# Attention tail and mixture-of-experts stage of a decoder layer: two programs with lockstep and separate order, or one with an explicit interleaved order

### What does this kernel compute?

```python
x = x + attention(layernorm(x), Wq, Wk, Wv, Wo)            # 32 query heads, 8 key heads, causal
x = x + cross_attention(layernorm(x), ctx, ctx)            # 8 heads, (query - heads) projected
# feed-forward: layernorm(x) -> xf
scores = sigmoid(xf @ gate_w.T)                            # [1024, 16]
s = scores + expert_bias
# keep the 2 best of 4 groups (by group maximum), then the 4 best experts in them
w = scores[chosen] / sum(scores[chosen])
h = silu(xf @ w1[e]) * (xf @ w3[e])                        # inner width 176
y = sum over the 4 chosen e of  w_e * (h_e @ w2[e])
z = (silu(xf @ sw1) * (xf @ sw3)) @ sw2                    # shared expert, inner width 352
x = x + y + z
```

### Which lines change?

The two programs become one. After the pipelined steps (which now drain for 2 steps and not for 16) each engine follows an explicit list of what is left of attention, of the three norm groups and of weight preparation. Tiles 6 and 7 are the third norm group. The logits are computed transposed, 16 experts by 256 or 512 tokens with the gate as the stationary operand, copied to SBUF and transposed back. The shared expert's tiles are pipelined on TensorE (first matmuls of tile i, second ones of tile i-2, transposes of tile i-1), and fewer of them stand ahead of the lookup. The one-hot operands of the lookup are made by six wide VectorE instructions, where 48 small ones on VectorE and 16 on GpSimd were used. The preparation of low parts of experts 0 to 5 is done on VectorE at other places. Gathered rows have nine places, and GpSimd issues nine gathers ahead of the first scatter.

```diff
         self.blocks = self.W[:, part(NT * TOPK * NBC)].rearrange("p (t k b) -> p t k b", t=NT, k=TOPK)
-        self.groups = [range(0, 4), range(4, 6)]
+        self.groups = [range(0, 4), range(4, 6), range(6, 8)]
         self.s_var = k.sem("f_var")
...
+        xg = late("rows_in", [P, 3, D])
+        row_slots = [x[:, j, :] for x in (xg, xn_last, XQ) for j in range(x.shape[1])]
+        row_slots += [WX[:, 2 * j:2 * j + 2, :].rearrange("p a n -> p (a n)") for j in range(2)]
+        ring = len(row_slots)
...
+            def send(g):
+                tiles = com.groups[g]
+                sp.wait_ge(f_xn, tiles.stop)
+                sp.dma_start(tab[tiles.start * P:tiles.stop * P, :].rearrange("(t p) d -> p t d", p=P), xns[g]
+                             ).then_inc(com.s_tab, 16)
+
+            send(0)
+            send(1)
+            sp.wait_ge(x_norm, NT)
+            sp.wait_ge(f_glo, 1)
             for e in range(EARLY, 8):
                 expert(e)
-            sp.wait_ge(s_xn, 2)
-            sp.dma_start(tab[last_tiles.start * P:T, :].rearrange("(t p) d -> p t d", p=P), xn[:]
...
+            steps.run(pool, step)
+            power(0)
+            cross_power(*tile(NT - 2))
+            cross_probs(*tile(NT - 3))
+            cross_power(*tile(NT - 1))
+            cross_probs(*tile(NT - 2))
+            power(1)
+            cross_probs(*tile(NT - 1))
             nc.gpsimd.memset(sel[:, NT, :], 0.0)
             nc.gpsimd.memset(ones[:], 1.0)
+            pool.wait_ge(s_res, NT)
             for c in cum:
-                last = nc.gpsimd.memset(c[:, :, 0:8], 0.0)
-            last.then_inc(s_zero, 1)
-            for e in range(EARLY, POOL_LOW):
-                expert_low(nc.gpsimd, pool, com, e, com.s_wlo)
...
             def rows_in(b):
-                if b >= 3:
-                    pool.wait_ge(b_xT, b - 2)
+                if b >= ring:
+                    pool.wait_ge(b_xT, b - ring + 1)
                 nc.gpsimd.indirect_dma_start(
-                    out=xg[:, b % 3, :], out_offset=None, in_=tab,
-                    in_offset=bass.IndirectOffsetOnAxis(ap=src_i[:, 1, b:b + 1], axis=0)).then_inc(b_in[b % 3], 16)
+                    out=row_slots[b % ring], out_offset=None, in_=tab,
+                    in_offset=bass.IndirectOffsetOnAxis(ap=src_i[:, 1, b:b + 1], axis=0)).then_inc(b_in[b % ring], 16)
 
             def rows_out(b):
                 pool.wait_ge(b_y, b + 1)
@@ -1232,17 +907,140 @@
 
             pool.wait_ge(com.s_tab, 48)
             pool.wait_ge(s_src, 1)
-            for b in range(3):
+            for b in range(ring):
                 rows_in(b)
             pool.wait_ge(s_dst, 1)
-            for n in range(NB + 4):
-                if n + 3 < NB:
-                    rows_in(n + 3)
-                if n >= 4:
-                    rows_out(n - 4)
-
-        @blk.scalar
+            for b in range(NB):
+                rows_out(b)
+                if b + ring < NB:
+                    rows_in(b + ring)
...
+            def logits_T(h):
+                act.wait_ge(s_lT, 2 * h + 1)
+                nc.scalar.copy(lT[:, h * HALF:(h + 1) * HALF], ps_z[0:E, :]).then_inc(s_lcopy, 1)
+
...
+            normed_high(1)
+            cross_exp(*seven)
+            logits_T(0)
+            cross_probs_T(*seven)
+            shared_high(1)
+            expert_high(nc, act, com, 0)
+            expert_high(nc, act, com, 1)
+            normed_high(2)
+            logits_T(1)
+            act.wait_ge(s_logits, 1)
+            nc.scalar.activation(ex[:].rearrange("p t e -> p (t e)"), logits, ACT.Exp, scale=-1.0).then_inc(s_gexp, 1)
+
...
+            steps.run(dve, step)
+            four, five, six, seven = (tile(NT - n) for n in (4, 3, 2, 1))
+            out_low(*unit(NUN - 2))
+            difference(*four)
+            out_low(*unit(NUN - 1))
+            cross_shift(*five)
+            cross_mean(*six)
+            cross_residual(*four)
+            stats(0)
+            cross_var(*six)
+            cross_sums(*five)
+            cross_norm(*six)
+            residual(*unit(NUN - 1))
+            cross_mean(*seven)
+            apply(0)
+            cross_var(*seven)
+            difference(*five)
+            cross_shift(*six)
+            cross_norm(*seven)
+            cross_residual(*five)
+            dve.wait_ge(f_ghi, 1)
+            nc.vector.tensor_tensor(com.gw[1][:], gate, as_f32(com.gw[0][:]), ALU.subtract).then_inc(f_glo, 1)
+            cross_sums(*six)
+            normed_low(0)
+            stats(1)
+            difference(*six)
+            apply(1)
+            cross_shift(*seven)
+            cross_residual(*six)
+            normed_low(1)
+            cross_sums(*seven)
+            shared_low(0)
+            difference(*seven)
+            shared_low(1)
+            cross_residual(*seven)
+            stats(2)
+            dve.wait_ge(s_const, 32)
+            nc.vector.tensor_copy(tri[:], tri_f).then_inc(s_tri, 1)
+            apply(2)
+            weight_low(0)
+            normed_low(2)
 
             def z_gated(i):
                 dve.wait_ge(z_up, i + 1)
...
-
-            z_tile(1)
+            z_gated(0)
+            z_gated(1)
             for t in range(NT):
                 last = nc.vector.max(top[:, t, :], msk[:, t, :])
             then(last)
@@ -1380,7 +1348,7 @@
                                            left[:].rearrange("p t (g e) -> p (t g) e", g=GE), -0.1 * MASKED,
                                            bc(gsel[:].rearrange("p t g -> p (t g)"), 2, E // GE),
                                            ALU.is_ge, ALU.mult).then_inc(s_sel, 1)
-            z_tile(2)
+            z_low(0)
             dve.wait_ge(s_sel, 1)
             body = slice(8, 8 + E)
             then(nc.vector.tensor_copy(cum[0][:, :, body], sel[:, 0:NT, :]))
@@ -1389,8 +1357,6 @@
                 then(nc.vector.tensor_tensor(y[:, :, body], x[:, :, body], x[:, :, 8 - s:8 + E - s], ALU.add))
             then(nc.vector.tensor_tensor(rank[:], cum[0][:, :, body], sel[:, 0:NT, :], ALU.mult))
             then(nc.vector.tensor_tensor(oh[:], bc(rank[:], 2, TOPK), bc(bc(ranks, 1, NT), 3, E), ALU.is_equal))
-            z_tile(3)
-
             dve.wait_ge(s_counts, 1)
             then(nc.vector.tensor_tensor(over[:], bc(counts[:, NT, :], 2, T // P), bc(limits, 1, E), ALU.is_gt))
             then(nc.vector.tensor_reduce(nblk[:], over[:], AX.X, ALU.add))
@@ -1400,33 +1366,30 @@
             by_rank = tmp[:].rearrange("p (t k e) -> p t k e", t=NT, k=TOPK)
             then(nc.vector.tensor_tensor(by_rank, oh[:], bc(base[:], 2, TOPK), ALU.mult))
             then(nc.vector.tensor_reduce(place[:].rearrange("p (t k) -> p t k", t=NT), by_rank, AX.X, ALU.add))
+            z_tile(1)
             then(nc.vector.tensor_copy(place_i[:, 0, :], place[:]))
             then(nc.vector.tensor_scalar(place_i[:, 1, :], place_i[:, 0, :], P - 1, None, ALU.bitwise_and))
-            nc.vector.tensor_copy(lane[:], place_i[:, 1, :]).then_inc(s_lane, 1)
-            dve.wait_ge(s_lane, 1)
+            then(nc.vector.tensor_copy(lane[:], place_i[:, 1, :]))
             then(nc.vector.tensor_tensor(block_at[:], place[:], lane[:], ALU.subtract))
-            z_tile(4)
-            for t in range(NT):
-                for r in range(TOPK):
-                    j = t * TOPK + r
-                    last = nc.vector.tensor_scalar(com.blocks[:, t, r, :], first_slot, block_at[:, j:j + 1],
-                                                   token[:, j:j + 1], ALU.is_equal, ALU.mult)
-                if t < NT // 2:
-                    for r in range(TOPK):
-                        j = t * TOPK + r
-                        last = nc.vector.tensor_scalar(com.onehot[:, t, r, :], iota, lane[:, j:j + 1], None,
-                                                       ALU.is_equal)
-                last.then_inc(s_pair, 1)
-                if t == 3:
-                    z_tile(5)
-            z_tile(6)
-
-            dve.wait_ge(s_inv, 1)
+            pairs = NT * TOPK
+            hot = com.blocks.rearrange("p t k b -> p (t k) b")
+            at_lane = com.onehot.rearrange("p t k m -> p (t k) m")
+            then(nc.vector.tensor_tensor(hot, bc(first_slot, 1, pairs), bc(block_at[:], 2, NBC), ALU.is_equal))
+            then(nc.vector.tensor_tensor(hot, as_f32(hot), bc(token, 2, NBC), ALU.mult))
+            for c in range(NT // 2):
+                part = slice(2 * c * TOPK, 2 * (c + 1) * TOPK)
+                nc.vector.tensor_tensor(at_lane[:, part, :], bc(iota, 1, 2 * TOPK), bc(lane[:, part], 2, P),
+                                        ALU.is_equal).then_inc(s_pair, 1)
+                if c == 1:
+                    z_tile(2)
+            z_tile(3)
+
+            dve.wait_ge(s_inverse, 1)
             then(nc.vector.tensor_scalar(src_i[:, 0, :], inverse, 1.0, None, ALU.subtract))
```

(114 more changed lines are left out.)

### What does the profiler show before the change?

One profiled execution on the slowest core, in us unless ns is written; L12 is line 12 of the kernel. 1 busy time (PEld: TensorE's weight loads), 2 busy tenths in 40 slices (PEclk: granted clock), 3 DMA queues, 4 the chain that ended last, 5 costly groups with the idle time before them and its releaser, 6 DMA issues. The chain is left out here.

```text
span 498.6 us, 8538 instructions
## 1 busy us (share of the span) xinstructions
PE 406.6 (82%) x2537; PEld 358.0 (72%) x2537; DVE 351.7 (71%) x774; ACT 197.7 (40%) x465; POOL 227.9 (46%) x222
## 2 busy tenths in 40 slices
PE   1999996789999999999965696665888999899920
PEld 0788884679989889898844596654876887788810
DVE  6899996477788889879868637984875434443437
ACT  2211222334555555456465143310774444544410
POOL 4299993123223322133212104433487777777620
PEclk9999998999999999999986678887899999999975
DMA  4333204455524425100081330007523233323257
GB/s 137 126 128 87 60 26 103 107 127 133 114 65 104 97 62 114 39 11 12 1 299 54 95 154 1 0 1 300 196 64 90 94 107 96 78 71 84 67 184 237
DMA packets 39715, 48.92 MB, mean 98 GB/s; under 512 B 22172, under 2 KB 30751, under 8 KB 39424
## 3 DMA queue, kind: packets, MB, share of 16 engines
q1 hardware_dynamic: 35168, 38.10, 26.5%
q0 software_dynamic: 4512, 10.37, 7.1%
HBM read 29.57 MB, written 8.26 MB: 76 GB/s over the span
## 5 line engine op out<-in xcount | busy, mean ns | idle before, releaser
L722 POOL TENSOR_TENSOR probabilities<-probabilities,row_inv 128x512 f32<-128x512 f32 x32 | 33.4, 1044 | 112.7 <-DVE row_inv L862 112.7
L1222 POOL DMA_INDIRECT rows_in<-token_rows,row_source x47 | 49.8, 1059 | 33.4 <-issue 12.5
L1228 POOL DMA_INDIRECT expert_rows<-rows_out,row_target x47 | 50.2, 1067 | 16.7 <-issue 13.8
L743 ACT ACTIVATE probabilities<-probabilities 128x512 f32<-128x512 f32 x32 | 20.2, 632 | 64.6 <-DVE probabilities L854 64.6
L124 PE MATMUL ps_first<-experts,rows_T_hi 128*128 (+1 forms) x94 | 35.8, 381 | 10.7 <-issue 8.5
L124 PE MATMUL ps_y<-wo_hi,out_T_hi 128*128 128x256 f32 x128 | 40.3, 315 | 0.0
L125 PE MATMUL ps_y<-wo_lo,out_T_hi 128*128 128x256 f32 x128 | 36.1, 282 | 0.0
L126 PE MATMUL ps_y<-wo_hi,out_T_lo 128*128 128x256 f32 x128 | 36.0, 281 | 0.0
L943 PEld LDWEIGHTS ps_scores<-k_blocks,q_tile 128*128 128x128 f32 x256 | 34.6, 196 | 1.6
L965 PE MATMUL ps_outT<-probs_T,v_blocks 128*128 128x256 f32 x128 | 34.2, 390 | 1.3 <-DVE out_T_lo L832 1.3
L943 PE MATMUL ps_scores<-k_blocks,q_tile 128*128 128x128 f32 x256 | 34.6, 279 | 0.0
(11 more groups left out here) (249 smaller groups left out, 1257.8 us busy)
## 6 DMA issues: line engine op xcount, KB each, us to landing
expert_raw<-in_experts SPq DMA_DIRECT2D x16, 608.0 KB, 7.5
q_tile<-q_rotated SPq DMA_DIRECT2D x64, 128.0 KB, 2.3
ranked_rows<-expert_rows SPq DMA_DIRECT2D x4, 1024.0 KB, 6.7
w_raw<-in_wqk SPq DMA_DIRECT2D x10, 256.0 KB, 2.7
v<-in_wo SPq DMA_DIRECT2D x2, 1024.0 KB, 5.2
k_blocks<-k_rotated SPq DMA_DIRECT2D x64, 32.0 KB, 1.9
v_blocks<-v SPq DMA_DIRECT2D x32, 64.0 KB, 2.2
x<-in_x SPq DMA_DIRECT2D x4, 256.0 KB, 3.9
```

The lines of the kernel that those rows point to most:

```text
L722: nc.gpsimd.tensor_tensor(e, e, bc(ri[:, q % 4, :], 2, SEQ), ALU.mult).then_inc(s_norm, 1)
L743: nc.scalar.activation(EX[:, r % 4, :, :], EX[:, r % 4, :, :], ACT.Exp, scale=SCALE).then_inc(s_exp, 1)
L1222: nc.gpsimd.indirect_dma_start(out=xg[:, b % 3, :], out_offset=None, in_=tab, in_offset=bass.IndirectOffsetOnAxis(ap=src_i[:, 1, b:b + 1], ...
L1228: nc.gpsimd.indirect_dma_start(out=rows, out_offset=bass.IndirectOffsetOnAxis(ap=dst_i[:, b:b + 1], axis=0), in_=yb[:, b % 3, :], in_offse ...
```

### What were the times without the change?

| what | value |
|---|---|
| median time | 501.15 us |
| time of the profiled execution | 500.67 us |
| its span | 498.6 us |
| PE busy | 406.6 us (82%) |
| VectorE (DVE) busy | 351.7 us (71%) |
| ScalarE (ACT) busy | 197.7 us (40%) |
| GpSimd (POOL) busy | 227.9 us (46%) |
| mean granted TensorE clock | 0.926 of full speed |

### Did it help?

New time over old: 0.9658, so faster.

The kernel after the change takes 485.1 us (median of 4 runs, 482.69 to 485.83) where the kernel before takes 501.7 us (500.61 to 503.39): a ratio of 0.9658, with a 95% interval of 0.9613 to 0.9703. It is 16.6 us faster, and 10 us slower than forecast. The profiled execution took 485.83 us, its span is 484.0 us.

The account below looks back on a forecast made before the run. It took a serial stretch from the last attention residual to the first gather, then GpSimd's queue of a gather and a scatter per block, as bounds: 501 - 19 (earlier first gather) - 7 (early gathers) = 475 us, between 464 and 487 us.

Parts of the forecast that it names:

- the sum of 19: Up to the first gather: it starts about 19 us earlier, near 321 us instead of 339.66 us.
- The attention tail, forecast at 5 us: After the last attention residual: four weight splits of 1.4 us and their lockstep come off the path, about 5 us.
- From the norm to the routing, forecast at 6 us: Normed tiles to exponential, 12.5 us: six of eight tiles' logits are wide and done earlier, saving about 6 us.
- The routing, forecast at 8 of 42 us: Exponential to first gather: fewer shared tiles, wide instructions and an early start of three quarters of the lookup save about 8 us.
- that part may come back: Behind the lookup: shared-expert work there fills the first gather's 6.2 us and some more; no size given for the part returning.
- Nine places for gathered rows, forecast at 7 us: Pause before the first scatter: six more gathers take up to 8 us out of GpSimd's queue, counted as 7 us.
- TensorE, nine tenths busy, hold some of the gain back: Expert blocks: TensorE, busy some nine tenths, lets only part of the gathers' 8 us through; 7 us counted.
- the read-back and sum behind the last scatter stay as they are: After the last scatter at 476.53 us: read-back and sum unchanged, no gain counted.

### Why was the forecast right in direction and range, and 10 us too low?

The kernel gained 16 us, and by the traces most of it ahead of the expert blocks: their first matmul came at 348.42 us before, and at 333.21 and 335.91 us in two executions of the kernel after, 12.5 to 15.2 us earlier. The main cause is the order of TensorE's work: the expert logits of six tiles stand in the attention tail and not behind it, and part of the shared expert stands behind the routing's lookup (the matmuls that give the token numbers to gather) and not ahead of it. Up to the first gather the forecast came close, in part by luck: its terms of 5, 6 and 8 us measured 2 to 3, 6.5 and 10.3, and the misses cancel in the sum of 19. It overrated what came of the earlier gather.

- **The attention tail, forecast at 5 us.** The splits of the experts' weights (subtractions on VectorE that form their low parts) and the lockstep are gone from ahead of the last norm, which starts at 276.45 us and not at 280.49. Measured from the first attention residual, which varies by 2 us between executions though the code up to it is the same, the distance fell from 158.0 to 155.1 us and, in a second execution, to 155.9: 2 to 3 us. The mechanism was right as far as this shows, the term about twice too large; no run isolated it.
- **From the norm to the routing, forecast at 6 us.** It went from 16.4 us to 9.9 (last norm statistics to the routing's first instruction), 6.5 us. It is the place of the logits in the order: with untransposed logits the kernel took 485.9 us while those of six tiles stood in the attention tail, and 490.5 us with them put behind it, where the stretch took 15.2 us and not 9.75. It is not the transposition: the kernel as changed, with transposed logits, took 485.6 us.
- **The routing, forecast at 8 of 42 us.** It fell from 42.8 to 32.5 us. The forecast gave three reasons: fewer shared tiles ahead of the lookup, wide instructions in place of small ones, and an early start of three quarters of the lookup. With all shared tiles ahead of an undivided lookup again and the wide instructions kept, it took 42.0 us, so the wide instructions alone bring under 1 us. The first and the third reason were undone together by this. Half of the lookup ran early, not three quarters; by the chain of waits that spares 1.8 us (3.50 us for the whole lookup, 1.70 us for its second half), and the larger part is the place of the shared tiles. Whether the new order would gain as much with the small instructions is not shown.
- **The step that failed: that the 19 us at the first gather reach the end.** The first gather came 20.8 us earlier (339.66 to 318.89 us; 18.1 us in a second execution), the first expert matmul only 15.2 us (12.5 us). The shared tiles taken from ahead of the lookup stand behind it, between the gather and the first block, a stretch that takes 14.3 us in both executions and took 8.8 before; a weight split of 1.33 us on VectorE is on its chain too. The forecast said that part may come back and put no number on it: it is 5.6 us. Leaving out two shared tiles brought the kernel from 485.6 to 476.8 us with the gathers where they were. Putting the lookup back behind the shared tiles delayed the first gather by 9.4 us and cost 3.5 us at the end by the medians, 5.2 us by the traces.
- **Nine places for gathered rows, forecast at 7 us.** This term failed as well, and its reason was misread. The forecast had only three gathers ahead of the first scatter before the change, while the trace had eight (the first scatter is at 358.45 us, and a gather is issued each time a place is free), so nine places put one more ahead and not six. In the new order the places do count: with three of them the kernel takes 490.6 us in place of 485.6, 5.0 us more. TensorE then waits for the fourth gather, which stands ahead of the first block's result, and the first scatter comes 11.0 us after the first expert matmul in place of 8.5; that is half of the 5.0 us, and the other half, behind the first scatter, is not explained. In the kernel before the change the distance was 10.0 us. From the first expert matmul to the end the kernel before took 150.2 us, the kernel after 150.8 and 147.7 us in its two executions: of the 7 us at most 2.5 show.
- **What paces the expert blocks.** The forecast let TensorE, nine tenths busy, hold some of the gain back. With the scatters replaced by plain stores from SyncE the span fell by 20.4 us, at 2.20 us a block in place of 2.57: it is GpSimd's queue of two issues a block that sets the pace, in all kernels with scatters 118 to 122 us from the first scatter to the last. That the read-back and sum behind the last scatter stay as they are held: from its start to the end it is 20.8 us before and after.

By single runs the gain is 3.5 us (the lookup's place), 4.7 us (the logits' place), 5.0 us (the nine places), and by the traces 2 to 3 us (the attention tail). That this adds up to 15 to 16 of the 16 to 16.6 us is in part chance, as the traces divide the gain otherwise: 12.5 to 15.2 us up to the first expert matmul and at most 2.5 us behind it. Two effects that move single traces by 2 to 3 us are one reason. From the first expert matmul to the first scatter it took 8.5 us at a granted clock of 0.68 in the kernel after, and 6.5 us at 1.00 in the kernel with untransposed logits; and from the first scatter to the last two executions of the kernel after took 121.5 and 118.3 us.

### What carries over to other kernels?

A step that makes a result earlier is worth what the consumer can use: look from the result to the first instruction that needs it, and count what else that engine still has to do first, above all the work that was moved out of the way. A busy share of 90% does not name the pacing engine; add up each engine's time per round, issue gaps included, and take away one engine's work to see. What a piece of a change is worth when it is taken out of the new kernel is its worth in the new order: the nine places, 5.0 us there, gave at most 2.5 us between the old kernel and the new. Independent pieces such as the logits of early tiles are worth placing in a latency-bound tail; their shape mattered little there.

### What did the runs show of the hardware that was not expected?

From the first scatter on, GpSimd's issue of an indirect transfer mostly takes 0.97 to 1.01 us, and up to twice that when VectorE is in a subtraction of two SBUF operands at the time. (One issue, at 383.56 us, took 1.29 us without such a neighbour.) VectorE's rows and GpSimd's rows of the kernel after, side by side in time:

```profile
343.75 1.42 DVE L237 TENSOR_TENSOR experts<-expert_raw,experts 128x1216 fp32r<-128x1216 f32 x1
345.99 1.42 DVE L237 TENSOR_TENSOR experts<-expert_raw,experts 128x1216 fp32r<-128x1216 f32 x1
...
362.03 1.42 DVE L237 TENSOR_TENSOR experts<-expert_raw,experts 128x1216 fp32r<-128x1216 f32 x1
```

```profile
346.32 1.98 POOL L903 DMA_INDIRECT expert_rows<-rows_out,row_target  x1 [0.30 <-issue]
...
353.44 0.97 POOL L897 DMA_INDIRECT rows_in<-token_rows,row_source  x1 [0.30 <-issue]
354.71 1.01 POOL L903 DMA_INDIRECT expert_rows<-rows_out,row_target  x1 [0.30 <-issue]
...
362.19 2.10 POOL L897 DMA_INDIRECT xq<-token_rows,row_source  x1 [0.30 <-issue]
```

The issue at 346.32 us starts within the subtraction that runs from 345.99 to 347.41 and lasts 1.98 us; those at 353.44 and 354.71 us start in no such subtraction. From the first scatter on, nine issues are long, each beginning inside one of these weight splits, and together they are about 9 us longer than nine short ones. The length follows what was left of the split: in the nine traces of this case 95 issues begin inside a weight split, and 92 of them last 0.98 us plus the rest of the split, less 0.08 to 0.17 us, which is to say that they end 0.8 to 0.9 us after it. The other three (one at 358.26 us in this trace) began within 0.01 us of the split's start and were short. As GpSimd sets the pace there, this is time of the kernel, and part of what varies: in the second execution of the same kernel the issues inside splits cost under 8 us, and the stretch from the first scatter to the last was 3.2 us shorter. It is no gain of the change, as the kernel before has seven such issues, some 7 us longer than short ones. No run took the splits away. The Trainium skill, "SBUF — State Buffer", section "Who interferes with whom", says that a tensor_tensor with both inputs in SBUF contends with GpSimd's reads, and that the shared port pair is an exclusive lock where the order of issue decides who is blocked. The trace agrees in that an issue begun inside a split is longer by roughly what was left of it (1.09 us left at 346.32, 1.0 us longer). That page of the Trainium skill infers that such a subtraction leaves descriptor generation alone; the issues of these indirect transfers are lengthened all the same, and the measurement decides. Whether the descriptors wait or the reading of the row numbers from SBUF, no run shows.

It works the other way too. In the kernel before, the chain of waits shows it at one of the four running additions of the routing: 0.30 us for its neighbours, 2.80 us for the one that ran while GpSimd split an expert's weights (a row of GpSimd at 309.27 us, 2.87 us long).

```profile
309.18 0.30 DVE g_cumulative L1389
309.50 2.80 DVE g_cumulative L1389
312.33 0.30 DVE g_cumulative L1389
```

The change took these splits off GpSimd, and the four additions fell from 3.77 to 1.27 us. At most a small part of this shows in the sum: with the old order of shared tiles and no splits on GpSimd, routing to first gather took 42.0 us against 42.8.
